# Two attention heads on the two halves of TensorE's rows, and one maximum for a pair

## The diff under test

Two heads of a group are staged on rows 0 to 47 and the other two on rows 64 to 111, with the rows of the maxima right behind them (48 to 63, 112 to 127), so an E or M matmul takes one half of TensorE's rows, and matmuls of alternating halves follow each other. One copy of k serves both E and M. v is read from `v_pad` without being staged. The product of probabilities and v is issued in two halves of its columns (but for the last two key tiles of a masked core). M runs 24 steps ahead of E and the turn of the maxima stands 6 steps ahead; the maxima take four transfers. In the masked cores the mask is no longer added by a matmul: VectorE adds it, with an instruction that writes the sum back to PSUM and yields the maximum. In the unmasked core one maximum instruction reads two neighbouring banks. Loops are unrolled, and masked cores get filler matmuls beside each turn. The removed functions stand above as the kernel before; of them only few lines are repeated here.

```diff
 TERM_ROWS = len(Q_TERMS) * DH
-MAX_ROW = 64
+HALF_ROWS = 64
+MAX_ROW = TERM_ROWS
...
-        self.bank = [ctx.enter_context(nc.psum_tensor(f"bank{i}", [P, 512], F32)) for i in range(8)]
+        self.banks = ctx.enter_context(nc.psum_tensor("banks", [P, 8, 512], F32))
+        self.bank = [self.banks[:, i, :] for i in range(8)]
...
-def load_group(eng, b, g, qk_scr, v_pad, staging, staged):
+def load_group(eng, b, g, qk_scr, staging, staged):
+
+    q_st, k_st = staging
+    tokens = slice(b * SEQ, (b + 1) * SEQ)
+    q_rows, k_rows = (scr.rearrange("j (d h) t -> (j d) h t", h=HEADS) for scr in qk_scr)
+    for r in range(2):
+        heads, rows = slice(GROUP * g + 2 * r, GROUP * g + 2 * r + 2), slice(HALF_ROWS * r, HALF_ROWS * r + TERM_ROWS)
+        eng.dma_start(q_st[g][rows, :, :], q_rows[:, heads, tokens]).then_inc(staged[g], 16)
+        eng.dma_start(k_st[g][rows, :, :], k_rows[:, heads, tokens]).then_inc(staged[g], 16)
+
...
                 if u > 2 and u % 2:
-                    load_group(sp, 0, u // 2 - 1, qk_scr, v_pad, staging, staged)
+                    load_group(sp, 0, u // 2 - 1, qk_scr, staging, staged)
...
-            if consts:
-                mask, identb = consts
-                nc.vector.tensor_copy(mask[:, :], w["mask"][:, :])
-                nc.vector.tensor_copy(identb[:, :], env.ident[:, :])
+            if mask is not None:
+                nc.vector.memset(mask[:, 0:SEQ - P], 0.0)
+                nc.vector.tensor_copy(mask[:, SEQ - P:SEQ], w["mask"][:, :])
...
-    q_st = [st.sb(f"q_st{s}", [P, GROUP, SEQ], BF16) for s in range(SLOTS)]
-    kM_st = [st.sb(f"kM_st{s}", [P, GROUP, SEQ], BF16) for s in range(SLOTS)]
-    kE_st = [st.sb(f"kE_st{s}", [P, GROUP, SEQ], BF16) for s in range(SLOTS)]
-    v_st = [st.sb(f"v_st{s}", [P, TPS, GROUP, 32]) for s in range(SLOTS)]
-    zeroed = st.sem("zeroed")
+    q_st, k_st = ([st.sb(f"{n}{s}", [P, 2, SEQ], BF16) for s in range(SLOTS)] for n in ("q_st", "k_st"))
     with nc.Block() as block:
         @block.vector
         def _(dve):
-            for tile in (*kE_st, *kM_st[:2]):
-                last = nc.vector.memset(tile[:, :, :].rearrange("p h t -> p (h t)").bitcast(F32), 0.0)
-            last.then_inc(zeroed, 1)
-            dve.wait_ge(zeroed, 1)
-            for tile in kE_st:
-                nc.vector.memset(tile[MAX_ROW:MAX_ROW + M_PARTS, :, :], -1.0)
+            for tile in k_st:
+                for r in range(2):
+                    nc.vector.memset(tile[HALF_ROWS * r + 32:HALF_ROWS * (r + 1), :, :], -1.0)
 
         @block.gpsimd
         def _(pool):
-            for tile in (*q_st, *kM_st[2:]):
-                nc.gpsimd.memset(tile[:, :, :].rearrange("p h t -> p (h t)").bitcast(F32), 0.0)
-    return q_st, kM_st, kE_st, v_st
-
-
-def attention8_core(env, st, cfg, qk_scr, v_pad, o_raw, staging, staged, sent, consts):
+            for tile in q_st:
+                for r in range(2):
+                    nc.gpsimd.memset(tile[HALF_ROWS * r + 32:HALF_ROWS * (r + 1), :, :], 0.0)
+    return q_st, k_st
...
-    E_BANKS, M_BANKS = (4, 2) if causal else (2, 4)
-    FIRST_BANKS = 4
-    T_STEP = 3
-    e_bank, m_bank, o_bank, t_bank = env.bank[0:E_BANKS], env.bank[E_BANKS:E_BANKS + M_BANKS], env.bank[6], env.bank[7]
+    UNITS = BATCH * GROUPS
+    AHEAD = STEPS + STEPS // 2
+    o_bank = env.bank[7]
...
+    def half(r):
+        return slice(HALF_ROWS * r, HALF_ROWS * r + TERM_ROWS)
+
+    def with_max(r):
+        return slice(HALF_ROWS * r, HALF_ROWS * (r + 1))
+
+    def m_step(n):
+        i, s = divmod(n, STEPS)
+        qt, j, r = TPS - 1 - s // GROUP, s % GROUP // 2, s % 2
+        return i, s, qt, j, r, 2 * TPS * r + TPS * j + qt
+
+    def e_step(n):
+        i, s = divmod(n, STEPS)
+        kt, j, r = s // GROUP, s % GROUP // 2, s % 2
+        return i, s, kt, j, r, 2 * r + j
+
...
+        every, maxima, scores = (0, 1, 2, 3, 4, 5), (0, 1, 2, 3), (4, 5, 6)
+        for n in range(STEPS):
+            give(("m", n), every, n)
+        give(("t", 0), every, STEPS)
+        for n in range(STEPS, AHEAD):
+            give(("m", n), every, n + 2)
+        used = 0
+        for n in range(0, M_LAST, 2):
+            for k in range(2):
+                give(("e", n + k), scores, n + k)
+            if turns_at(n):
+                give(("t", turns_at(n)), maxima, used)
+                used += 2
+            for k in range(2):
+                if n + k + AHEAD < M_LAST:
+                    give(("m", n + k + AHEAD), maxima, used)
+                    used += 1
+
+    def turns_at(n):
+
+        i, s = divmod(n + AHEAD - 2, STEPS)
+        return i - 1 if s == 0 and i <= UNITS else 0
+
+    def wait_bank(pe, key):
+        if before[key] is None:
+            return
+        kind, n = before[key]
+        if kind == "m":
+            pe.wait_ge(max_done, maxima_to(n))
+        elif kind == "t":
+            pe.wait_ge(m_split, n + 1)
+        else:
+            pe.wait_ge(exp_done, n + 1)
+
+    def maxima_to(n):
+        return n + 1 if causal else n // 2 + 1
+
+    def pe_m(pe, n):
+        i, s, qt, j, r, _ = m_step(n)
+        g = i % GROUPS
+            pe.wait_ge(staged[g], 64 * (i // GROUPS + 1))
+        wait_bank(pe, ("m", n))
+        nc.tensor.matmul(env.bank[bank_of["m", n]][:, 0:keys_to(qt)], q_st[g][half(r), j, qt * P:(qt + 1) * P], k_st[g][half(r), j, 0:keys_to(qt)],
+                         start=True, stop=True).then_inc(m_ready, 1)
+
+    def pe_t(pe, i):
+        pe.wait_ge(max_done, maxima_to(STEPS * (i + 1) - 1))
+        wait_bank(pe, ("t", i))
         if causal:
-            mm = nc.tensor.matmul(out[:, qt * P:(qt + 1) * P], identb[:, :], mask[:, :], start=False, stop=True)
+            nc.tensor.matmul(env.bank[bank_of["t", i]][:, P:SEQ], env.ident[:, :], env.xT[:, P:SEQ], start=True, stop=True)
+        nc.tensor.transpose(env.bank[bank_of["t", i]][0:STEPS, 0:P], rowmax[i % 2][:, :], env.ident[:, :]).then_inc(turned, 1)
+
+        wait_bank(pe, ("e", n))
+        nc.tensor.matmul(env.bank[bank_of["e", n]][:, q_from(kt):SEQ], k_st[g][with_max(r), j, kt * P:(kt + 1) * P],
+                         q_st[g][with_max(r), j, q_from(kt):SEQ], start=True, stop=True).then_inc(e_ready, 1)
...
+    def pe_v(pe, i, kt, part):
+        b, g = divmod(i, GROUPS)
+        whole = causal and kt >= 2
+        if whole and part:
+            return
+        if part == 0:
+            if causal:
+                pe.wait_ge(masked, TPS * i + kt + 1)
+            else:
+                pe.wait_ge(exp_done, STEPS * i + GROUP * (kt + 1))
+            if kt == 0 and i:
+                pe.wait_ge(o_kept, i)
+        middle = (q_from(kt) + SEQ) // 2
+        cols = slice(q_from(kt), SEQ) if whole else (slice(q_from(kt), middle), slice(middle, SEQ))[part]
+        for h in range(GROUP):
+            mm = nc.tensor.matmul(o_bank[32 * h:32 * (h + 1), cols], v_pad[:, TPS * b + kt, GROUP * g + h, :],
+                                  probs[:, kt, h, cols], start=kt == 0 and part == 0, stop=kt == TPS - 1 and (whole or part == 1))
+        if whole or part:
+            mm.then_inc(pv_done, 1)
+    def pe_keep_busy(pe):
+
+
+        for _ in range(4):
+            nc.tensor.matmul(o_bank[:, :], env.ident[:, :], env.xT[:, 0:SEQ], start=True, stop=True)
+
+    def dve_max(dve, n):
+        i, s, qt, j, r, col = m_step(n)
+        bank = bank_of["m", n]
         if causal:
-            pe.wait_ge(masked, TPS * i + kt + 1)
-        else:
-            pe.wait_ge(exp_done, EXP0 + STEPS * i + GROUP * (kt + 1))
+            dve.wait_ge(m_ready, n + 1)
+            src, out = env.bank[bank][:, 0:keys_to(qt)], rowmax[i % 2][:, col:col + 1]
+            nc.vector.tensor_tensor_reduce(out=src, in0=src, in1=mask[:, SEQ - keys_to(qt):SEQ], scale=1.0,
+                                           scalar=-3.0e38, op0=ALU.add, op1=ALU.max, accum_out=out).then_inc(max_done, 1)
+        elif r:
+            dve.wait_ge(m_ready, n + 1)
+            nc.vector.tensor_reduce(rowmax[i % 2][:, col - 2 * TPS:col + 1:2 * TPS], env.banks[:, bank - 1:bank + 1, :], AX.X,
+                                    ALU.max).then_inc(max_done, 1)
+
+    def dve_split(dve, i):
+        nc.vector.tensor_copy(m_part[i % 2][:, 0, :], rows).then_inc(split_step, 1)
...
+    def act_exp(act, n):
+        i, s, kt, _, _, h = e_step(n)
+        if s % GROUP == 0 and i:
+            act.wait_ge(pv_done, TPS * (i - 1) + kt + 1)
+        act.wait_ge(e_ready, n + 1)
+        nc.scalar.activation(probs[:, kt, h, q_from(kt):SEQ], env.bank[bank_of["e", n]][:, q_from(kt):SEQ], ACT.Exp,
+                             scale=scale).then_inc(exp_done, 1)
+        if s == GROUP and i:
+            act_keep(act, i - 1)
...
+            for r in range(2):
+                row = q_st[g][HALF_ROWS * r + MAX_ROW + j:HALF_ROWS * r + MAX_ROW + j + 1, :, :].rearrange("p h (t q) -> p (h t) q", q=P)
+                sp.dma_start(row, m_part[i % 2][2 * TPS * r:2 * TPS * (r + 1), j, :]).then_inc(m_rows[g], 16)
```

(184 more changed lines are left out.)

55 lines of the change are left out of this document (3 added, 52 removed).

## The computation

```python
scale = 1.0 / jnp.sqrt(jnp.array(Hd, dtype=x.dtype))
logits = jnp.einsum('bhqd,bhkd->bhqk', q, k) * scale
mask = jnp.tril(jnp.ones((T, T), dtype=x.dtype))
big_neg = jnp.array(-10000000000.0, dtype=x.dtype)
logits = logits + (1.0 - mask)[None, None, :, :] * big_neg
attn = jax.nn.softmax(logits, axis=-1)
out = jnp.einsum('bhqk,bhkd->bhqd', attn, v)
out = jnp.transpose(out, (0, 2, 1, 3)).reshape(B, T, D)
return jnp.einsum('btd,de->bte', out, w_out) + b_out
```

## Where the time went without the edit

| | |
|---|---|
| median of 3 runs | 2419.74 us (2414.19 to 2432.5) |
| profiled execution, its span | 2421.45 us, 2419.5 us |
| PE busy | 1896.1 us, 78% |
| DVE busy | 1774.8 us, 73% |
| ACT busy | 1016.7 us, 42% |
| POOL busy | 883.1 us, 36% |
| mean granted TensorE clock | 0.874 of full speed |

### Its profile

One profiled execution on the slowest core, in us unless ns is written; L12 is line 12 of the kernel. 1 busy time (PEld: TensorE's weight loads), 2 busy tenths in 40 slices (PEclk: granted clock), 3 DMA queues, 4 the chain that ended last, 5 costly groups with the idle time before them and its releaser, 6 DMA issues. The chain is left out here.

```text
span 2419.5 us, 31456 instructions
## 1 busy us (share of the span) xinstructions
PE 1896.1 (78%) x8382; PEld 934.8 (39%) x8458; DVE 1774.8 (73%) x3305; ACT 1016.7 (42%) x1969; POOL 883.1 (36%) x835
## 2 busy tenths in 40 slices
PE   4989988989383798569996983898755888839997
PEld 2433333433162343422223441444621233337775
DVE  4788888787646775368883485874367999879998
ACT  1334333334232466025774101565145666525553
POOL 3567666666302133120001013232102666634443
PEclk8899999999686899679998897999685988859998
DMA  2000000000002652153430005541002000020000
GB/s 86 3 5 5 3 5 5 3 5 3 27 1 83 124 86 45 55 147 58 71 57 2 0 1 158 90 82 34 4 16 53 0 0 0 0 88 1 0 0 18
DMA packets 104886, 86.17 MB, mean 36 GB/s; under 512 B 20978, under 2 KB 99316, under 8 KB 104148
## 3 DMA queue, kind: packets, MB, share of 16 engines
q1 hardware_dynamic: 104788, 85.02, 15.8%
HBM read 46.71 MB, written 19.92 MB: 28 GB/s over the span
## 5 line engine op out<-in xcount | busy, mean ns | idle before, releaser
L503 PE MATMUL bank<-stg_kM_st,stg_q_st 128*128 128x512 bf16 (+3 forms) x726 | 240.1, 340 | 67.6 <-PEq L265 53.0
L2168 ACT ACTIVATE l0a_core_probs<-bank 128x512 f32<-128x512 f32 x256 | 152.1, 598 | 326.4 <-PE bank L2081 320.6
L521 PE MATMUL bank<-stg_q_st,stg_kE_st 128*128 128x512 bf16 (+3 forms) x748 | 236.6, 332 | 20.3 <-ACT l1f_core_probs L584 6.1
L1483 POOL TENSOR_TENSOR l3scan_hc<-l3scan_state,l3scan_c_sb 128x512 f32<-128x512 f32 x128 | 162.2, 1270 | 81.9 <-DVE l3scan_state L1465 74.2
L555 DVE TENSOR_REDUCE l1f_core_rowmax<-bank 128x1 f32<-128x512 f32 x256 | 158.8, 679 | 36.6 <-PE bank L503 27.5
L2008 DVE TENSOR_REDUCE l0a_core_rowmax<-bank 128x1 f32<-128x512 f32 x256 | 168.8, 664 | 18.9 <-PE bank L1988 17.2
L1423 PE MATMUL bank<-l3scan_hc,ident 128*128 128x512 f32 x256 | 152.9, 688 | 30.2 <-DVE l3m_zs L1475 21.0
L584 ACT ACTIVATE l1f_core_probs<-bank 128x512 f32<-128x512 f32 x256 | 139.3, 598 | 80.9 <-PE bank L521 77.1
L2198 POOL TENSOR_TENSOR l0a_core_total<-l0a_core_total,l0a_core_probs 128x1024 f32<-128x1024 f32 x64 | 155.0, 2422 | 8.6 <-ACT l0a_core_probs L2168 1.6
L1988 PE MATMUL bank<-l0a_core_k_hi,l0a_core_q_split 128*128 128x512 f32 x256 | 150.4, 595 | 9.2 <-DVE l0a_core_rowmax L2008 5.4
L1465 DVE TENSOR_TENSOR_SCAN l3scan_state<-l3scan_decay,bank 128x512 f32<-128x512 f32 x128 | 153.9, 1208 | 1.5 <-ACT l3scan_decay L1445 1.5
(11 more groups left out here) (503 smaller groups left out, 4354.1 us busy)
## 6 DMA issues: line engine op xcount, KB each, us to landing
l3g_w<-in_l3f_w SPq DMA_DIRECT2D x18, 256.0 KB, 5.9
stg_v_st<-l1a_v_v_pad SPq DMA_DIRECT2D x16, 256.0 KB, 5.1
stg_v_st<-l1f_v_v_pad SPq DMA_DIRECT2D x16, 256.0 KB, 5.1
stg_v_st<-l2a_v_v_pad SPq DMA_DIRECT2D x16, 256.0 KB, 4.9
stg_q_st<-l1a_q_scr SPq DMA_DIRECT2D x16, 192.0 KB, 3.4
stg_kM_st<-l1a_k_scr SPq DMA_DIRECT2D x16, 192.0 KB, 4.3
stg_kE_st<-l1a_k_scr SPq DMA_DIRECT2D x16, 192.0 KB, 4.9
stg_q_st<-l1f_q_scr SPq DMA_DIRECT2D x16, 192.0 KB, 3.4
```

Source lines behind the costliest of these rows:

```text
L503: mm = nc.tensor.matmul(out[:, 0:keys_to(qt)], q_st[g][:, h, qt * P:(qt + 1) * P], kM_st[g][:, h, 0:keys_to(qt)], start=True, stop=not causal)
L521: nc.tensor.matmul(e_bank[s % E_BANKS][:, q_from(kt):SEQ], kE_st[g][:, h, kt * P:(kt + 1) * P], q_st[g][:, h, q_from(kt):SEQ], start=True, ...
L1483: nc.gpsimd.tensor_tensor(hc[n % HC_RING][:, :], state[n % RING][:, :], c_sb[n % RING][:, :], ALU.mult).then_inc(hc_done, 1)
L2168: nc.scalar.activation(probs[p % 2][:, kt, h, :], e_bank[(p + s + (s >= SUM_AT)) % 2][:, :], ACT.Exp, scale=scale).then_inc(exp_done, 1)
```

## Forecast, written ahead of the run

TensorE was taken to hold the pace in the cores, with VectorE setting it in the unmasked core after the change; savings of 35, 30 (both masked cores) and 15 us (preparations) sum to 80, hence 2340 us, between 2285 and 2400.

## Timing with the edit

The kernel now needs 2.7% more time.

The changed kernel takes 2487.01 us (median of 4 runs, 2485.75 to 2487.79) against 2421.68 us for the kernel before in the same comparison: a ratio of 1.0266, with a 95% interval of 1.0226 to 1.0306. It is 65 us slower. In the profiled execution the span grew from 2419.5 to 2485.8 us, by 66.

What follows compares the result with a forecast made beforehand.

Steps and rivals of the forecast that it cites:

- the sum of 80 us: Whole kernel: 35 us less in the unmasked core, 30 in both masked cores, 15 in the preparations; hence 2340 us.
- the strongest way to the other side: Turn only 6 steps before use: 48 groups each wait some 3 us, 144 in all, 2484 us; slower: chance 0.08.
- a falling clock: TensorE's clock falls because TensorE has less to do; works like the shorter lead, no size of its own.
- matmuls on different halves overlap: Unmasked core: if two matmuls on different row halves overlap, the 131 us of mostly E and M shrink towards 65.
- 135 us of the unmasked core: Unmasked core: TensorE, busy 198.3 of 215 us, would need about 135, and VectorE would then set the pace.
- 35 us less: Unmasked core: from 215 us to near 180, with waits as now around VectorE's work.
- 15 us from the pair instruction: Unmasked core: one maximum over two banks takes VectorE's work from 158 us to 143.
- a core of 180 us: Unmasked core: its end near 180 us, VectorE's 143 us of work plus waits as now.
- The 1.36 us of the prediction: Unmasked core, VectorE: time of two single maxima, against 1.2 us for a pair instruction.
- 155 us: Each masked core: mask matmuls go, VectorE needs about 141 us, core about 155: 15 less, 30 for both.
- The 70 ns for delivering the maximum besides: Masked cores: estimated extra VectorE time per addition that also yields the maximum, 18 us for 256.
- 15 us were forecast: Preparations: smaller first loads save an estimated 3 us a group, smaller fills some 5 once: 15 together.

## Review

### Why the prediction was wrong

**The main cause.** The change lets TensorE run out of work once in every group of heads. The row maxima of a group, which come from its matmuls M, are turned by TensorE, split by VectorE and carried by transfers into the rows that the matmul E before the exponential reads. After the turn the kernel before had twelve E and twelve M to do before it needed these rows; the changed kernel has four E and six M, 3.2 us of work in a masked core, while the way there (turn, split, four transfers) takes 4.7 us. TensorE then stands for 1.5 us in each of 15 groups, and in the masked cores its granted clock drops to 1.2 GHz for some 6 us after, so that these cores run at 0.75 and 0.73 of full speed instead of 0.98 and take 218 and 222 us instead of 170 and 171. With the turn put ahead of twelve E again, every instruction the same and only their order changed, the kernel took 2357.6 us instead of 2487.0 (2421.7 before the change); below, this is the early turn, and the change as it stands has the late one. M ran 8 steps further ahead in it too, since a turn follows the last M of its group. The late turn needs the rest of the change to do its harm: in the kernel before, with two transfers and the turn put six E and six M ahead of its use, the maxima took 4.0 us and found 4.1 us of work, and the kernel took 2430.4 us against 2422.3.

**The failed step** is that the sum of 80 us held nothing for the wait of TensorE for the maxima. That wait stood beside the sum as the strongest way to the other side (each group could wait some 3 us, 2484 us in all) and got 8 chances in 100, without the handoff being set against the work that covers it. The runs showed 129 us for the late turn, the wait and the lower clock together. The trace of before had the parts: 0.28 us for the turn, 0.27 and 0.28 for the split, 0.58 for the issue of each transfer, now four, which is 3.2 us before any landing, against six steps of a group of 16 that was meant to take 9.7 us in a masked core, or 3.6 us; and the six steps hold only four E.

That the 2484 us nearly came is luck in part. The 3 us a group are close to what a masked core lost (55 us by the late turn, 3.4 for each of 16 groups), but they were meant as wait alone, with 3.6 us from issue to landing; here the last of four transfers landed about 1.1 us after its issue ended, and the wait is 1.5 us. The 3 us were also put on all 48 groups, while the late turn cost the unmasked core 13 us and not 48. The rest of a masked core's loss comes after the wait. The prediction mentioned a falling clock but gave it no price; two added matmuls placed in the wait of each group raised the clock of a masked core from 0.75 to 0.92 and made it 18 us shorter, without any transfer coming sooner. The unmasked core waited too, 16.5 us in all, but kept its clock at 1.00 but for its start and lost only 13 us by the late turn.

**TensorE's rows in two halves.** That matmuls on different halves overlap was right: two E of 512 columns are done in 0.39 us (at 2.4 GHz), where one takes 0.39; in the kernel before the matmul behind an E of 512 columns starts 0.23 us after it. The Trainium skill states this in "TensorE: Matmul & The Clock Gate", Part 3 on packing small matmuls: matmuls in distinct row groups run at the same time, with starts some 4 ns apart. The trace agrees as far as it resolves. What was too large is the relief that the prediction drew from it. TensorE should have needed 135 us of the unmasked core and VectorE should have set the pace; with the early turn TensorE was busy 168.7 us there and VectorE 156.6. The products with v, now in two halves of their columns, took 78.3 us of TensorE's time instead of 67.2, and the rest 90 instead of 65.

**The unmasked core.** 35 us less were forecast, of 215 us; from its first maximum to its last product it went from 222.1 to 200.3 us, 22 less with the late turn, and to 187.1, 35 less, with the early one. That the forecast is met there is luck in part. It was 15 us from the pair instruction and then a core of 180 us "with waits as now"; these were 57 of 215 us, and 143 and 57 make 200. What went was TensorE's work (busy 204 us before, 169 after) and with it VectorE's waiting, from 56 to 31 us. The pair instruction added little: with single maxima and the early turn the core took 191.7 us instead of 187.1 and the kernel 2358.9 us instead of 2357.6. The 1.36 us of the prediction was twice the length of a record, and records of VectorE overlap: ten single maxima took 6.19 us and five pairs 5.76, so a pair saves 0.09 us instead of 0.16. By the prediction's own figures 128 pairs would even have saved 21 us, not 15.

**The masked cores.** 155 us were forecast for each; with the early turn they took 163, and 218 and 222 as the change has it. The 155 again left VectorE fewer waits than it had (46 of 169.5 us). The 70 ns for delivering the maximum besides had no row under it. The record of the instruction is 517 ns long on average with 138 more for the read of the accumulator, but against a plain maximum it made VectorE busy 132 us instead of 118 in a core, 55 ns for each of 256. With the late turn it was no burden: VectorE was busy only 132 of 218 us, and with a plain maximum in its place the kernel took 2481.8 us instead of 2487.0. In "VectorE: DVE Perf Modes", the section on two Vector instructions with no wait between them, the Trainium skill says that an operation which also writes out its accumulator is two instructions. The trace shows both, 256 of each in a core.

**Outside the cores** 15 us were forecast and 11 came, 9.9 of them before the first core.

**The sum.** 80 us less than 2420 were forecast, 2340 us. With the lead put back the change does give 62 to 64 us; the handoff took 129 away. A range that reached only to 2400 us left no room for it.

### What to carry to other kernels

When a change makes an engine's steps faster or a handoff longer, the distance between a value's production and its use has to be counted again in microseconds: length of the chain (turn, split, each transfer's issue, landing) against the work that is really queued ahead of the use. Count that work by its instructions: here "six steps" were four E and six M in the changed kernel, and six E and six M in the kernel before with its turn as late. If the chain is longer, the loss on TensorE isn't always the gap alone, since the work behind a short gap can run at half the clock, as in these masked cores; read the granted clock in stretches of a few microseconds around one gap. And the price of a short instruction is the distance from start to start in a full stretch, not its record's length.

### What was not expected of the hardware

After a gap much shorter than the work around it the clock fell: TensorE of a masked core was busy 2.89 of 3 us, then 1.07 of 3, 1.5 us of it in one wait, and then the clock was at 1.2 GHz for some 6 us in which TensorE was busy all the time. Filled with other matmuls, the same places gave a clock of 0.92 over the core instead of 0.75. Gaps of about 1.0 us left the clock at 1.00 throughout the middle of the unmasked core.

Issuing a transfer of the maxima took SyncE's queue 0.63 us for 2 KB and 0.58 for 4 KB, so splitting each of two transfers in two raised their issue on the chain from 1.16 to 2.65 us.
